# Transposing a window's layer-norm output on TensorE instead of by DMA

### What does this kernel compute?

```python
q, k, v = x @ Wq + bq, x @ Wk + bk, x @ Wv + bv      # 16 heads of 64
# window i attends to windows i-1 and i, causal mask, softmax
x = layernorm(x + attention(q, k, v) @ Wo + bo)
x = layernorm(x + x @ W.T + b + (x @ V_r) @ C.T)
```

### What does the change do?

`post_X` no longer uses DMA. TensorE transposes the eight 128x128 blocks of `x2b` into the PSUM bank `u0`, read as bf16, and VectorE copies the bank to `x2fm` in one instruction. `u0` also holds the softmax sums and half of the attention output. The call moves from late in one turn of the loop to the start of the next, behind `post_A1`, which transposes the attention output in the same way through `u1`.

```diff
         def post_X(gi):
             pw = gi % 2
+            u0bf = u0[:].bitcast(BF16)
             x2b_r = R[f"x2b_{pw}"]
             x2fm_r = R[f"x2fm_{pw}"]
-            xw = x2b_r.rd() + x2fm_r.wr()
-            for c in range(NCH):
-                tok = kb.emit("sy", lambda e, c=c, pw=pw: e.dma_start_transpose(
-                    x2fm[:, pw, c, :],
-                    x2b[:, pw, c * 128:(c + 1) * 128]),
-                    waits=xw, inc="dt1", n=16)
-                xw = []
+            fns = [(lambda e, c=c, pw=pw: e.transpose(
+                u0bf[0:128, c * 128:(c + 1) * 128],
+                x2b[:, pw, c * 128:(c + 1) * 128], ident[:])) for c in range(NCH)]
+            tok = kb.group("pe", fns, waits=x2b_r.rd() + R["u0"].wr(), inc="pe")
             x2b_r.did_rd(tok)
-            x2fm_r.did_wr(("dt1", kb.cnt["dt1"]))
+            R["u0"].did_wr(tok)
+            tok = kb.emit("ve", lambda e, pw=pw: e.tensor_copy(
+                out=x2fm[:, pw], in_=u0bf[0:128, 0:1024].rearrange(
+                    "p (c f) -> p c f", c=NCH)),
+                waits=R["u0"].rd() + x2fm_r.wr(), inc="ve")
+            R["u0"].did_rd(tok)
+            x2fm_r.did_wr(tok)
...
                 post_A1(gi - 1)
                 pre_B(gi - 1)
             if gi - 2 >= 0 and PHASE >= 4:
+                post_X(gi - 2)
                 pre_C2(gi - 2)
...
                 post_B1(gi - 1)
                 post_B2(gi - 1)
-                post_X(gi - 1)
```

### What does the profiler show before the change?

How to read it: one execution, slowest core, us unless ns; L and a number is a source line. 1 busy time by engine, 2 the same in 40 slices (tenths; PEclk the granted TensorE clock), 3 DMA queues, 4 the chain that set the end, 5 groups by cost and what they waited for, 6 DMA issues and landing times.

```text
span 2907.4 us, 36859 instructions; the slowest of 8 cores (2881.2 to 2907.4 us)
## 1 busy us (share of the span) xinstructions
PE 1736.5 (60%) x12222; PEld 881.0 (30%) x12412; DVE 549.3 (19%) x1518; ACT 1048.5 (36%) x1701; POOL 419.9 (14%) x297
## 2 busy tenths in 40 slices
PE   0146483857748385674748476474848657484864
PEld 0113241423324242332423233232323323242332
DVE  1102121120311112031211203122120312212032
ACT  2113242443424244242424334242433424243343
POOL 0001102020210202021021202111120211112011
PEclk9967686968778696877869687786968777696876
DMA  6410111020111102011110202011110201111001
GB/s 188 119 59 10 31 43 35 14 70 17 56 33 41 36 13 70 18 56 33 43 35 21 64 14 66 23 52 27 31 54 14 66 22 52 27 31 54 14 26 38
DMA packets 193216, 124.43 MB, mean 43 GB/s; under 512 B 171522, under 2 KB 171522, under 8 KB 193028
## 3 DMA queue, kind: packets, MB, share of 16 engines
q1 hardware_dynamic: 183812, 88.50, 11.4%
q0 software_dynamic: 9216, 33.56, 3.0%
HBM read 54.81 MB, written 33.55 MB: 30 GB/s over the span
## 4 chain that ended last, share of the span: by engine, by line
PE 39%; SPq 30%; ACT 9%; DVE 6%; DMA 6%; issue 6%; POOL 3%; ACTq 0%; DVEq 0%; POOLq 0%
SPq L600 22%; PE p L640 14%; PE p L394 8%; SPq L409 8%; PE p L661 8%; PE p L483 4%; ACT ep L724 3%; ACT aofm L539 3%; DVE y L449 2%; DMA x2fm<-x2b 2%; ACT outb L576 2%; PE ps L421 2%; PE u L805 1%; PE u L760 1%; DVE y L509 1%
## 5 line engine op out<-in xcount | busy, mean ns | idle before, releaser
L421 PE MATMUL ps<-x2fm,vr 128*32 128x128 bf16 x512 | 61.4, 295 | 526.3 <-DMA x2fm<-x2b 509.2
L521 POOL DMA_DIRECT2D out<-outb x64 | 36.7, 574 | 2189.9 <-ACT outb L576 2176.3
L539 ACT ACTIVATE aofm<-y 128x1024 bf16<-128x1024 f32 x128 | 135.3, 1057 | 600.3 <-DVE y L449 435.4
L724 ACT ACTIVATE ep<-ps 128x512 bf16<-128x512 f32 x496 | 296.2, 597 | 82.2 <-PE ps L703 7.6
L703 PE MATMUL ps<-qfm,kfm 64*128 64x128 bf16 x1792 | 172.3, 253 | 242.1 <-ACT ep L724 238.5
L394 PE MATMUL p<-wo,aofm 128*128 128x512 bf16 x961 | 305.0, 487 | 19.5 <-issue 19.4
L483 PE MATMUL p<-wt,x2fm 128*128 128x512 bf16 x961 | 294.8, 474 | 9.8 <-issue 8.6
L741 DVE TENSOR_TENSOR ep<-ep,m 128x2048 bf16<-128x2048 bf16 x64 | 87.5, 1368 | 1097.7 <-ACT ep L724 970.0
L640 PE MATMUL p<-xfm,wq 128*128 128x512 bf16 x1007 | 231.0, 386 | 66.8 <-DMA xfm<-xb 35.8
L661 PE MATMUL p<-wv,xfm 128*128 128x512 bf16 x1008 | 222.8, 379 | 0.8
L640 PE MATMUL p<-xfm,wk 128*128 128x512 bf16 x993 | 222.0, 379 | 1.6
(11 more groups left out here) (78 smaller groups left out, 1726.4 us busy)
## 6 DMA issues: line engine op xcount, KB each, us to landing
x_sb<-x SPq DMA_DIRECT2D x16, 2048.0 KB, 8.1
out<-outb POOLq DMA_DIRECT2D x64, 512.0 KB, 3.1
xfm<-xb SPq DMA_TRANSPOSE x512, 2.3
x2fm<-x2b SPq DMA_TRANSPOSE x512, 2.3
y<-Wq SPq DMA_DIRECT2D x8, 512.0 KB, 4.5
y<-Wk SPq DMA_DIRECT2D x8, 512.0 KB, 4.1
y<-Wv SPq DMA_DIRECT2D x8, 512.0 KB, 4.3
y<-Wo SPq DMA_DIRECT2D x8, 512.0 KB, 4.3
```

The costliest lines, as they stand in the source:

```text
L421: fns = [(lambda e, ci=ci, pw=pw: e.matmul(ps[0][0:32, 128:256], vr[:, ci, :], x2fm[:, pw, ci, :], start=(ci == 0), stop=(ci == NCH - 1))) ...
L539: tok = kb.emit("ac", lambda e: e.activation(aofm[:].rearrange("p c f -> p (c f)"), ybuf[:], AF.Square, accum_out=cols[:, C_VAR:C_VAR + 1] ...
L724: tok = kb.emit("ac", lambda e, b=bank, g=g: e.activation(ep[:, g, :], b[:], AF.Exp, scale=0.125), waits=bres.rd() + eres.wr(), inc="ac")
```

### How fast was the old version?

| | |
|---|---|
| time, median of 2 runs | 2909.34 us (2907.7 to 2910.97) |
| time of the profiled execution | 2908.99 us |
| its span, slowest core (core 2); all cores | 2907.4 us; 2881.2 to 2907.4 us |
| PE (TensorE matmul) busy | 1736.5 us, 60% |
| ACT (ScalarE) busy | 1048.5 us, 36% |
| DVE (VectorE) busy | 549.3 us, 19% |
| POOL (GpSimd) busy | 419.9 us, 14% |
| mean granted TensorE clock, core 2 | 0.787 of full speed |
| chain that ended last, by engine | PE 39%, SPq 30%, ACT 9%, DVE 6%, DMA 6%, issue 6%, POOL 3% |

### What was expected?

SyncE's queue, not TensorE, was taken to set the end where the change acts. From 2909 us, 26.1 us in each of 15 super-tiles (392) and 25 us of other waits came off: 2492, predicted as 2490 us, between 2440 and 2550.

### Faster or slower?

New time over old: 0.8661, so faster.

The changed kernel takes 2528.83 us (median of 11 runs) against 2909.62 us for the kernel before on the same chip (median of 10 runs). The ratio is 0.8661 with a 95% interval of 0.8637 to 0.8685, which is 390 us less. The forecast was 2490 us, between 2440 and 2550: the measured time lies in that range, 30 to 39 us above the forecast.

A forecast was written before the change was run, and what follows sets the result against it.

The forecast's parts named there:

- Not all of the wait is won, because the same queue feeds the next projection: At the projection after window 3: it starts when xfm lands, at 1671.3 instead of 1695.2 us, so 23.9 us are won.
- a new wait of 5.6 us: Ahead of the projection: TensorE arrives at 1665.7 us, but xfm is ready only at 1671.3 us.
- The forecast's waits: TensorE's waits at the rank-32 matmul in one super-tile before: 29.5 us in window 3 and 2.2 us in window 1.
- The added work is nearly free: Eight TensorE transposes (0.61 us) and one VectorE copy per window fall, outside window 0, into the scores' 5.3 us ScalarE wait.
- a cost of 0.7 us in window 0 alone: Only window 0 pays for the added transposes and copy, some 0.7 us.
- What the clock gives or takes after the changed idle times I count as zero: TensorE's granted clock after the changed idle times: no time gained or lost, counted as zero.
- 26.1 us in each super-tile: Gain per super-tile: 23.9 us at the projection plus window 1's 2.2 us, in 15 super-tiles 392 us.
- the forecast gain of 417 us: Whole kernel: 392 us from 15 super-tiles plus 25 us from other rank-32 matmul waits, taken from 2909 us.
- 25 us outside the 15 super-tiles: Other waits at the rank-32 matmul, mostly in the tail: 34 us, of which 25 were counted as gain.
- The base: The one profiled super-tile before the change from which the forecast read its waits, with its projection starting at 1695.2 us.

### Why was the prediction right?

**The main cause of the gain is that eight DMA transposes per window no longer stand behind 32 others in SyncE's queue.** Before, TensorE stood idle for 526.3 us in all ahead of the rank-32 matmul, 509.2 of them put down to the transposed layer-norm output (`x2fm`), 28 to 33 us at a time in the last of the four windows of each super-tile. After, it stands idle there for 21.3 us. That the place in the queue and not the transposes themselves made that wait was shown by a run with the same DMA transposes in another order: with half of the input's transposes issued behind the eight, the kernel took 2682.2 us, 230 us less than before, and the wait for `x2fm` was 222.7 us.

All but 2 us of the difference of the span, 389.6 us, adds up from TensorE's side as follows (us, core 2, kernel before and after):

| | before | after | difference |
|---|---|---|---|
| idle ahead of the rank-32 matmul | 526.3 | 21.3 | -505.0 |
| idle ahead of the q projection | 66.8 | 140.8 | +74.0 |
| idle ahead of the scores | 271.6 | 249.4 | -22.2 |
| TensorE busy | 1736.5 | 1802.1 | +65.6 |
| sum | | | -387.6 |

**Not all of the wait is won, because the same queue feeds the next projection: right.** The forecast said that the projection would start when the last of its 32 input transposes has landed, with a new wait of 5.6 us in a super-tile. The trace has about 8 us in a typical one and 96.6 us in all. With 8 of the 32 transposes left out the kernel took 2379.7 us, 140 us less than the changed kernel, and that wait was gone: the queue still sets the end after the change.

That the new wait is 8 us and not 5.6 is in part a wait of the kernel before that the forecast did not see as one of the queue's. In the super-tile that the forecast was read from, TensorE also waited 2.25 us in window 2. The profile names ScalarE, but the last of the window's eight transposes was issued at about 1624.1 us and so landed at about 1626.4 us (2.3 us from issue to landing). SyncE's queue in the kernel before, then TensorE:

```profile
1614.92 10.41 SPq L409 DMA_TRANSPOSE x2fm<-x2b  x8
1627.80 12.91 SPq L600 DMA_TRANSPOSE xfm<-xb  x10
...
1626.74 1.01 PE L421 MATMUL ps<-x2fm,vr 128*32 128x128 bf16 x8 [2.25 <-ACT ep L724]
```

This wait goes too, and it brings TensorE forward by as much against the 32 transposes, which start at 1627.80 us behind the cast and do not wait for TensorE. In the super-tile shown of the kernel after, window 3's rank-32 matmul starts 20.6 us behind the first of the 32 issues (23.2 in the forecast), all 32 have landed 45.0 us behind that issue (43.5), and TensorE takes 16.6 us to the projection (14.7). With 0.3 us from landing to start, that makes 8.1 us against 5.6.

The forecast's waits hold on average and not one by one, which is luck: over 14 super-tiles before, window 3 waited 31.3 us (29.5 in the forecast, which is that of the super-tile before the one it moved; that one had 30.3) and window 1 only 1.0 us (2.2), which adds up to nearly the same.

**The added work is nearly free: right, with a remainder.** The forecast put the eight TensorE transposes (0.61 us) into the time in which the scores wait for ScalarE, and named a cost of 0.7 us in window 0 alone, which its sum then left out. With transposes and copy left out, the kernel took 2495.36 us, 24 us below the changed kernel, and not 84 us as it would with all of this work on the chain. In window 0 they too lie ahead of a wait, that for `xfm`, so leaving them out of the sum did no harm. A typical period, from one projection's start to the next, is as long with the added work as without it, and over the cores with a mean clock of 0.84 or more the two kernels are 5 us apart.

**"What the clock gives or takes after the changed idle times I count as zero": this term was mis-sized.** The forecast gained 26.1 us in each super-tile, and the trace shows 24.4 on average over 14 periods. Two of them took 153.6 us, with the clock low through the whole projection; the other twelve took 143.4 us on average, 25.8 us less than the average before. Those two alone are 20 us of the 27 us by which the forecast gain of 417 us exceeded the measured one. The other 7 us are at the ends: the forecast counted 25 us outside the 15 super-tiles, and the trace has 17 us in the tail and 1 at the start.

Elsewhere the clock takes time from TensorE that does not reach the end. The five groups of matmuls with 512 columns (three projections, output projection, linear layer) were busy for 1275.6 us before and for 1318.2 us after, 42.6 us more for the same work. Behind the new wait of 8 us the q projection starts at a low granted clock (0.90 over its first 16 us, where 12 of 16 projections had 1.00 before; 418 ns a matmul over the run against 386). But a wait of about 2 us for ScalarE inside it, 29.3 us in all before, is gone, and the three projections together took about 43.1 us in a typical super-tile, where they took 43.5 or more. In window 3 the linear layer's matmuls took 3.40 us in ten of 15 super-tiles before and take about 5.1 us now, ahead of the wait for `xfm`.

The base was also the shortest of the periods before, 164.3 us, in the super-tile in which a new sequence starts and the first window has half the score matmuls. The average was 169.2, and in that very super-tile the gain was 21.1 us (164.3 to 143.2).

The windows of the kernel after (busy time of each engine, then granted clock, DMA share and GB/s) show two projections, a slow and a usual one, each in its first 16 us and the rest:

```profile
457.00:473.00 16.00, 15.65 (x58) 6.52 (x60) 0.00 (x0) 4.48 (x7) 3.77 (x3) 0.79 0.40 131
473.00:500.00 27.00, 26.83 (x103) 11.16 (x104) 0.00 (x0) 8.33 (x14) 0.00 (x0) 0.81 0.00 1
...
1338.00:1354.00 16.00, 15.87 (x67) 6.93 (x69) 0.00 (x0) 5.21 (x8) 3.47 (x3) 0.90 0.36 131
1354.00:1381.00 27.00, 26.84 (x123) 12.14 (x124) 0.00 (x0) 9.88 (x16) 0.00 (x0) 1.00 0.00 1
```

In the same 27 us of gapless matmuls the clock is 0.81 in one and 1.00 (2.4 GHz) in the other, and 103 matmuls run instead of 123. The slow one lies between the two levels of 1.2 and 2.4 GHz. What set it off no run shows.

**What the forecast left unsaid is that the gain needs the new place of the call.** With the TensorE transposes at the old place, late in the turn and right behind the layer norm, the kernel took 2785.06 us, 0.9566 of the time before: 263 of the 390 us were lost. TensorE takes its work in order and stood 6.2 us in each of 64 turns until ScalarE had written its input; the forecast never priced that place. For the DMA version the move alone would have changed nothing: SyncE's queue holds only these transposes, the input's and the loads, and their order stays the same (so by the program; it was not run).

### What carries over to other kernels?

When small DMA transposes share a queue, price each at its issue time and ask which consumer stands behind the longest batch. Here the order of the queue alone was worth 230 us, and moving one stream off it 390 us. A transfer that moves from a queue to a compute engine may have to move in the program too, as here, to a point where its input is long ready and the engine waits anyway. Cap the forecast gain by the next user of the same queue, and take the base from the average period rather than from one that happens to be on the screen. Look also for waits put down to an engine that had long been done: here one of 2.25 us was the queue's.

### What did the runs show of the hardware?

- A DMA transpose of 128x128 bf16 from SBUF to SBUF occupies SyncE's queue for 1.23 us, 1.27 us from one issue to the next, and lands 2.3 us (median) after its issue. Eight of them on TensorE take 0.61 us (0.22 us each, overlapping), and one VectorE copy of all eight from PSUM takes 0.69 us. The Trainium skill ("VectorE: DVE Perf Modes", section "The three transpose paths") gives 1309 ns by DMA and 390 ns by TensorE for one, without saying whether that is queue time or time to landing; the order of the two ways is the same here, the 1.27 us from issue to issue are near its DMA figure, and eight in a row on TensorE cost less than eight times its figure.
- In the profile after, two of 16 projections on core 2 ran at a granted clock of 0.79 to 0.81 throughout, although TensorE had no gap in them, and took 50.9 us instead of about 43.1. Core 3 had the same two slow (50.4 and 50.5 us); on the other six cores none took longer than 44.5 us. The Trainium skill ("TensorE: Matmul & The Clock Gate", Part 1) describes a peak-current limit that takes a whole die to 13/16 (0.8125) of full speed; the value agrees with these rows, but its reach does not, since on cores 0 and 1 of the same die no projection took longer than 44.2 us. No run here shows what set it off, nor whether the changed kernel meets it more often because its cores do more matmuls at a time.
